# Attention with scores on 32-row strips and values as 32-column weights

**Profile.** The page is one execution under the profiler, slowest core; times in us unless marked ns, Lnnn a source line. Parts: engine busy times, 40 slices in busy tenths (PEclk is TensorE's granted clock), DMA queues, the critical chain, the costliest instruction groups (busy, mean ns, idle before and its releaser), DMA issues.

```text
span 2075.0 us, 32399 instructions
## 1 busy us (share of the span) xinstructions
PE 1890.8 (91%) x9724; PEld 1560.6 (75%) x9725; DVE 1000.1 (48%) x1641; ACT 676.9 (33%) x1437; POOL 326.2 (16%) x410
## 2 busy tenths in 40 slices
PE   8998999998998999999489999499989998999992
PEld 3897787876886888888367777388868777898971
DVE  2233554555455444555244555534355554545665
ACT  1210322233323323343122332344433233334441
POOL 0000000000040222222110110400000061434430
PEclk9999999999999999999779999699999999999995
DMA  7000000001023443535710001000050004545566
GB/s 306 0 0 0 1 0 0 0 1 41 1 92 142 153 152 106 192 147 187 261 48 1 0 0 41 1 1 0 1 208 1 0 1 124 188 145 174 198 210 228
DMA packets 75302, 173.89 MB, mean 84 GB/s; under 512 B 16192, under 2 KB 22496, under 8 KB 69600
## 3 DMA queue, kind: packets, MB, share of 16 engines
q1 hardware_dynamic: 63968, 141.45, 19.1%
q0 software_dynamic: 11264, 31.53, 4.5%
HBM read 150.87 MB, written 22.08 MB: 83 GB/s over the span
## 4 chain that ended last, share of the span: by engine, by line
PE 80%; DVE 10%; DMA 3%; issue 3%; ACT 2%; POOL 1%; DVEq 1%; SPq 1%; ACTq 0%; POOLq 0%
PE PS L577 31%; PE PS L878 16%; PE PS L898 9%; PE PS L840 8%; PE PS L581 5%; PE PS L635 5%; PE PS L690 4%; DVE R L1277 2%; DMA WC<-in_e_gu 1%; DVE SC L1408 1%; PE PS L589 1%; DVE SC L1340 1%; DVE XL L1415 1%; DVE WE L1603 1%; DVE stat L1260 1%
## 5 line engine op out<-in xcount | busy, mean ns | idle before, releaser
L878 PE MATMUL PS<-WE,XE 128*128 128x512 f32 (+1 forms) x1944 | 401.2, 364 | 8.7 <-DVE WE L1603 7.3
L878 PEld LDWEIGHTS PS<-WE,XE 128*128 128x128 f32 x1944 | 343.3, 191 | 51.0 <-issue 9.5
L577 PE MATMUL PS<-XH,GU 128*128 128x512 f32 x864 | 280.9, 394 | 12.8 <-DVE XL L1415 9.6
L581 PE MATMUL PS<-CST,SC 128*128 128x128 f32 (+1 forms) x1213 | 181.9, 287 | 81.9 <-DVE SC L1306 33.8
L581 PEld LDWEIGHTS PS<-CST,SC 128*128 128x128 f32 (+1 forms) x1213 | 150.8, 151 | 114.1 <-issue 52.6
L898 PE MATMUL PS<-WE,XE 128*128 128x512 f32 (+1 forms) x855 | 213.7, 401 | 13.3 <-DVE WE L1603 7.5
L1603 DVE TENSOR_TENSOR WE<-WC,WE 128x704 fp32r<-128x704 f32 (+2 forms) x144 | 191.6, 1371 | 65.7 <-ACT WE L1113 43.3
L840 PE MATMUL PS<-DN,HID 128*128 128x512 f32 x840 | 202.3, 390 | 3.4 <-DVE HID L1587 3.2
L577 PEld LDWEIGHTS PS<-XH,GU 128*128 128x128 f32 x864 | 164.3, 190 | 49.0 <-DVE XL L1415 9.9
L898 PEld LDWEIGHTS PS<-WE,XE 128*128 128x128 f32 (+1 forms) x855 | 157.4, 190 | 46.8 <-DVE WE L1603 8.2
L840 PEld LDWEIGHTS PS<-DN,HID 128*128 128x128 f32 x840 | 157.3, 188 | 37.5 <-DVE HID L1587 5.0
(11 more groups left out here) (201 smaller groups left out, 2269.8 us busy)
## 6 DMA issues: line engine op xcount, KB each, us to landing
WC<-in_e_gu SPq DMA_DIRECT2D x16, 2048.0 KB, 8.7
WC<-in_e_gu SPq DMA_DIRECT2D x32, 704.0 KB, 4.3
WC<-in_e_d SPq DMA_DIRECT2D x16, 1024.0 KB, 7.2
WC<-in_e_d SPq DMA_DIRECT2D x16, 512.0 KB, 4.1
WAB<-ytok SPq DMA_DIRECT2D x8, 1024.0 KB, 12.2
WAB<-in_s_w SPq DMA_DIRECT2D x1, 5632.0 KB, 16.6
WAB<-in_base_gu SPq DMA_DIRECT2D x1, 4096.0 KB, 23.0
xrows<-SC SPq DMA_DIRECT2D x16, 256.0 KB, 2.6
```

Of the source, the lines that this page charges most:

```text
L577: last = nc.tensor.matmul(out, lhsT, rhs, start=n == 0, stop=n == len(pairs) - 1)
L581: return nc.tensor.transpose(out, src, ident if ident_ is None else ident_)
L878: last = nc.tensor.matmul(PS[:, 2 * blk + part, 0:bw], lhsT, rhs, start=k == 0 and m == 0, stop=k == KC - 1 and m == 2)
```

**Old kernel.**

| what | before |
|---|---|
| median of 3 runs | 2073.22 us |
| span of the profiled execution | 2075.0 us |
| TensorE busy | 1890.8 us (91%) |
| TensorE weight loads busy | 1560.6 us (75%) |
| VectorE busy | 1000.1 us (48%) |
| ScalarE busy | 676.9 us (33%) |
| GpSimd busy | 326.2 us (16%) |
| chain of waits: share on TensorE | 80% |
| chain of waits: share on VectorE | 10% |

**Task.**

```python
q, k, v = (project(layernorm(x), w).reshape(b, s, 16, 32) for w in (Wq, Wk, Wv))
scores = einsum('bthd,bshd->bhts', q, k) * (1 / sqrt(32))
# second attention only: scores = where(causal, scores, -inf)
attn = softmax(scores, axis=-1)
ctx = einsum('bhts,bshd->bthd', attn, v)
x = x + ctx.reshape(b, s, 512) @ Wo + bo
```

**Modification.**

- The queries are kept once (qT), without zeroed copies. A score product contracts over one head's 32 partitions.
- A unit has four heads of two neighbouring groups and two of the four 32-row strips, instead of four heads of one group. Heads of one strip share a bank.
- The causal mask is put into the banks first, two heads by one product, and the scores are added to it.
- VectorE divides the exponentials by their sums before they are transposed (weights).
- In the value products 32 columns of the values are the weights and 128 queries move, so the context comes out with channels on the partitions. The division of the context, its transposes (context_flip) and their buffer go.

```diff
-        qz = WAB[:, 8192:12288].rearrange("p (g h n) -> p g h n", g=NG, h=HPG)
+        qT = chunks(WAB[:, 8192:9216])
...
+        def head(n, slot):
+            pair, rows = n % NG // 2, n % 2
+            return 2 * pair + slot % 2, 2 * rows + slot // 2
...
 # TensorE
                 def scores(b, n):
...
-                    for h in range(HPG):
-                        out = two_banks(n)[:, h, 0:w]
-                        last = nc.tensor.matmul(out, qz[:, g, h, P * t:P * t + P], kT[:, g, 0:w], start=True, stop=not causal_)
-                        if causal_:
-                            last = nc.tensor.matmul(out[:, P * t:P * t + P], identb[:, :], causalb[:, :], start=False, stop=True)
+                    if causal_:
+                        for r in range(2):
+                            nc.tensor.matmul(two_banks(n)[:, 2 * r:2 * r + 2, P * t:P * t + P], identb[:, :],
+                                             causalb[:, :].unsqueeze(1).to_broadcast([P, 2, P]), start=True, stop=False, skip_group_check=True)
+                    for h in range(2):
+                        for r in range(2):
+                            g, q = head(n, 2 * r + h)
+                            rows = slice(HD * q, HD * q + HD)
+                            last = nc.tensor.matmul(two_banks(n)[:, 2 * r + h, 0:w], qT[rows, g, P * t:P * t + P], kT[rows, g, 0:w],
+                                                    start=not causal_, stop=True, skip_group_check=causal_)
                     last.then_inc(s["s"], 1)
                 def flips(b, n):
-                    pe.wait_ge(s["e"], HEAD + 2 * NG * b + n + 1)
+                    pe.wait_ge(s["pn"], HEAD + 2 * NG * b + n + 1)
...
                 def mixes(b, n):
                     if g == 0:
-                        pe.wait_ge(s["cn"], HEAD + 2 * b + t)
+                        pe.wait_ge(s["cte"], HEAD + 2 * b + t)
                     for f in range(2):
                         pe.wait_ge(s["pt"], HEAD + 4 * NG * b + 2 * n + f + 1)
-                        for hh in range(2):
-                            c = HD * (HPG * g + 2 * f + hh)
-                            last = product(PS[:, 6, c:c + HD], [(PT[:, f, hh, j, :], V[:, j, c:c + HD])
-                                                                for j in range(keys(causal_, t))])
+                        for j in range(keys(causal_, t)):
+                            for hh in range(2):
+                                group, q = head(n, 2 * hh + f)
+                                c = HD * (HPG * group + q)
+                                last = nc.tensor.matmul(PS[HD * q:HD * q + HD, 6, P * group:P * group + P], V[:, j, c:c + HD],
+                                                        PT[:, f, hh, j, :], start=j == 0, stop=j == keys(causal_, t) - 1,
+                                                        tile_position=(0, HD * q))
...
                         if n == NG:
-                            context_flip(b, 0, nxt)
-                        if n == NG + 1:
-                            project(b, 0)
+                            project(b, 0, nxt)
 # ScalarE
                 def context_out(b, t):
-                    act.wait_ge(s["ct"], HEAD + 2 * b + t + 1)
-                    nc.scalar.activation(ctxT.rearrange("p k n -> p (k n)"), PS[:, 7, :], ACT.Copy).then_inc(s["cte"], 1)
+                    act.wait_ge(s["ctx"], HEAD + 2 * b + t + 1)
+                    act.wait_ge(s["y"], HEAD + 2 * b + t)
+                    nc.scalar.activation(ctxT.rearrange("p k n -> p (k n)"), PS[:, 6, :], ACT.Copy).then_inc(s["cte"], 1)
...
-                        if n == NG + 2:
+                        if n == NG + 1:
                             context_out(b, 0)
 # VectorE
                 def queries_out(b):
-                        v.scalar_tensor_tensor(qz[:, g, :, :], PS[:, g // 2, PIX * (g % 2):PIX * (g % 2) + PIX].unsqueeze(1).to_broadcast([P, HPG, PIX]),
-                                               small(A["qb"], g), headmask.unsqueeze(2).to_broadcast([P, HPG, PIX]),
-                                               ALU.add, ALU.mult).then_inc(s["qe"], 1)
+                        v.tensor_scalar(qT[:, g, :], PS[:, g // 2, PIX * (g % 2):PIX * (g % 2) + PIX], small(A["qb"], g), None,
+                                        ALU.add).then_inc(s["qe"], 1)
...
-                def context(b, t):
-                    c = slice(4 * NG * t, 4 * NG * t + 4 * NG)
-                    own(v.reciprocal(rinv[:, c], sums[:, c]))
-                    dve.wait_ge(s["ctx"], HEAD + 2 * b + t + 1)
-                    dve.wait_ge(s["ct"], HEAD + 2 * b + t)
-                    v.tensor_tensor(ctxn.rearrange("p (h d) -> p h d", h=HEADS), PS[:, 6, :].rearrange("p (h d) -> p h d", h=HEADS),
-                                    rinv[:, c].unsqueeze(2).to_broadcast([P, HEADS, HD]), ALU.mult).then_inc(s["cn"], 1)
+                def weights(b, n):
+                    w = P * keys(causal_, n // NG)
+                    dve.wait_ge(s["e"], HEAD + 2 * NG * b + n + 1)
+                    own(v.reciprocal(slots_of(rinv, n), slots_of(sums, n)))
+                    for h in range(HPG):
+                        g, q = head(n, h)
+                        c = HEADS * (n // NG) + HPG * g + q
+                        ins = v.tensor_scalar(PR[:, n % 2, h, 0:w], PR[:, n % 2, h, 0:w], rinv[:, c:c + 1], None, ALU.mult)
+                    ins.then_inc(s["pn"], 1)
...
                     for n in range(2 * NG):
                         flipped(b, n)
                         if n + 2 < 2 * NG:
                             tops(b, n + 2)
-                        if n == NG - 1:
-                            context(b, 0)
+                        if n + 1 < 2 * NG:
+                            weights(b, n + 1)
```

More of the change, by code:

```diff
@@ L184, in build @@
         V = chunks(XT[:, 2048:2048 + 2 * D], 2)
-        qz = WAB[:, 8192:12288].rearrange("p (g h n) -> p g h n", g=NG, h=HPG)
+        qT = chunks(WAB[:, 8192:9216])
         PR = SC[:, 0:2048].rearrange("p (u h n) -> p u h n", u=2, h=HPG)
         PT = SC[:, 2048:3072].rearrange("p (s h j n) -> p s h j n", s=2, h=2, j=2)
-        ctxn = SC[:, 3072:3584]
         ctxT = chunks(SC[:, 3584:4096])
@@ L265, in sems @@
             return {n: sem(f"{prefix}_{n}") for n in names.split()}
-        att = sems("att", "var rstd xn tp xnt qk qe ke v ve s nm e t pt ctx cn ct cte y d res")
+        att = sems("att", "var rstd xn tp xnt qk qe ke v ve s nm e pn t pt ctx cte y d res")
         lnp = sems("ln", "var rstd xn tp xnt low cols st")
@@ L313, in two_banks, with slots_of @@
             return PS[:, 2 * (n % 2):2 * (n % 2) + 2, :].rearrange("p b (h n) -> p (b h) n", h=2)
+        def head(n, slot):
+            pair, rows = n % NG // 2, n % 2
+            return 2 * pair + slot % 2, 2 * rows + slot // 2
+        def slots_of(ap, n):
+            pair, rows = n % NG // 2, n % 2
+            first = HEADS * (n // NG) + 2 * HPG * pair
+            both = ap[:, first:first + 2 * HPG].rearrange("p (h r) -> p r h", h=2)
+            return both[:, 2 * rows:2 * rows + 2, :]
         hidden_ps = {l: [PS[0:w, 4 + m, 0:(to - c) * P].rearrange("p (c n) -> p c n", n=P) for m, (w, c, to) in enumerate(EXP[l]["pieces"])]
@@ L680, in scores @@
                 def scores(b, n):
-                    t, g = n // NG, n % NG
+                    t = n // NG
                     if n == 0:
@@ L705, in flips @@
                                 last = flip(PS[:, 4 + f, PIX * hh + P * j:PIX * hh + P * j + P],
-                                            PR[:, n % 2, 2 * f + hh, P * j:P * j + P])
+                                            PR[:, n % 2, 2 * hh + f, P * j:P * j + P])
                         last.then_inc(s["t"], 1)
@@ L711, in mixes, with project @@
                     if g == 0:
-                        pe.wait_ge(s["cn"], HEAD + 2 * b + t)
+                        pe.wait_ge(s["cte"], HEAD + 2 * b + t)
                     for f in range(2):
                         pe.wait_ge(s["pt"], HEAD + 4 * NG * b + 2 * n + f + 1)
-                        for hh in range(2):
-                            c = HD * (HPG * g + 2 * f + hh)
-                            last = product(PS[:, 6, c:c + HD], [(PT[:, f, hh, j, :], V[:, j, c:c + HD])
-                                                                for j in range(keys(causal_, t))])
+                        for j in range(keys(causal_, t)):
[5 more added lines that the diff above has]
+                                                        tile_position=(0, HD * q))
                     if g == NG - 1:
                         last.then_inc(s["ctx"], 1)
-                def context_flip(b, t, nxt):
-                    pe.wait_ge(s["cn"], HEAD + 2 * b + t + 1)
+                def project(b, t, nxt):
+                    pe.wait_ge(s["cte"], HEAD + 2 * b + t + 1)
                     if t:
@@ L729, in context_flip @@
                         pe.wait_ge(s["res"], HEAD + 2 * b)
```

(21 more changed lines are left out.)

**After the run.** The kernel now needs 2.3% more time.

The kernel with the change takes 2125.05 us (median of 4 runs, 2118.76 to 2126.87) where the one before took 2075.39 us on the same chip: the ratio is 1.0227, with a 95% interval of 1.0205 to 1.0249. The change makes it slower by some 50 us.

The account below looks back on a forecast made before the run. VectorE was to set the pace in the attention stages; four unmasked and four masked images add 2 + 16 = 18 us, the lower clock 2 us, giving 2093 us against 2075, between 2064 and 2122.

Parts of the forecast that it names:

- TensorE's need falls to about 3.1 us a unit: Unmasked attention: overlapping row strips cut TensorE's work per unit from 4.7 us to about 3.1 us.
- VectorE takes over the pace, in a loop of 4.75 us a unit that is no longer than a unit before: Unmasked attention: VectorE's copies, maxima, reciprocal and scalings plus 0.55 us of waits make 4.75 us, against TensorE's 4.7.
- 2 us for a lower granted clock while TensorE waits: Whole kernel: 2 us added because TensorE's granted clock drops while it waits.
- the forecast had only 0.55 us in the loop: Attention loop: first transposes wait for the scalings and copies for the transposes, another 0.55 us.
- Unmasked images 2 us up in all, masked ones 16, so 18: Both attentions, four images each: unmasked near even to 1 us up, masked about 4 us an image; 18 us.
- the stretch that the forecast named (60 us of a masked image): Masked attention, an image's first units: VectorE already the gate, with TensorE busy 56.21 of 60 us.
- Projecting the first tile inside the loop costs 1.3 us: Attention loop: projecting the first tile there adds 1.3 us.
- The 1.5 us put down for semaphores and drains: Attention image: semaphores and drains add about 1.5 us.
- Half of the first two units' scores saved, 1.4 us: Start of an attention image: half of the first two units' scores are saved, 1.4 us.
- The rival, faster if the scalings run at 0.2 us each and overlap with the transposes' wait: Attention: unit about 4.1 us, 4 us off each unmasked image, masked even, kernel 2058 us; chance of faster 0.21.
- the 0.33 of the forecast: VectorE in the attention loop: one scaling of 128x256 estimated at 0.33 us.

**Why the prediction was wrong.**

The main cause of the +50 us is the loop in which TensorE and VectorE wait for each other, made by scaling the exponentials on VectorE ahead of the transposes, together with the fall of TensorE's clock while it runs. The clock is the larger part. With fillers, three whole-array products behind six of an image's eight units whose output nobody reads, the clock rose from 0.85 to 0.95 and from 0.77 to 0.93, and the kernel took 2093.14 us, 15.7 us above the kernel before instead of 49.7. With the reciprocals and scalings alone taken out (a single run, with other values), the two attentions took 247.8 and 272.4 us instead of 302.2 and 320.7.

Time and mean granted clock of the two attentions in every kernel that was run:

| kernel | unmasked attention | masked attention |
|---|---|---|
| before | 282.8 us, 0.96 | 288.8 us, 0.91 |
| whole change | 302.2 us, 0.85 | 320.7 us, 0.77 |
| row-tiled scores alone | 293.1 us, 0.87 | 294.7 us, 0.84 |
| scalings and 32-column values alone | 315.8 us, 0.90 | 316.5 us, 0.87 |
| whole change with fillers | 292.0 us, 0.95 | 296.7 us, 0.93 |
| whole change without scalings | 247.8 us, 0.96 | 272.4 us, 0.87 |
| row-tiled scores with fillers | 299.1 us, 0.93 | 309.8 us, 0.89 |
| before, with fillers | 309.0 us, 0.96 | 304.6 us, 0.95 |

- **TensorE's need falls to about 3.1 us a unit: right, but from 4.34 and not from 4.7 us.** The 4.7 was added up from the busy times of three groups, whose records overlap one another; in the timeline a unit before lasts 4.34 us. Four row-tiled scores take 1.06 us instead of 1.73, eight value products as 32-column weights 1.0 instead of 1.7 to 1.8 (all at full clock). The Trainium skill, "TensorEngine Tiling (Array Packing)", Key Properties, says that different tiles can load weights and multiply in parallel. This trace agrees, with four products of 256 columns in 1.06 us where they took 1.73 one after another.
- **VectorE takes over the pace, in a loop of 4.75 us a unit that is no longer than a unit before: right in kind, too short.** The VectorE terms were near (two copies 1.29, maxima and their scaling 1.4, reciprocal and four scalings 1.5 us). But the forecast let the copies end last before the maxima. The chain shows that it is TensorE's eight transposes and four scores, 1.09 us each, against 0.55 + 1.3 us for the copies. So the loop took 5.23 us at full clock, 0.89 us more than a unit before, where the forecast had it even. That the scores stand in the loop is VectorE's order: it took the maxima of a later unit first, while the exponentials to be scaled had been ready for 3.5 us.
- **"2 us for a lower granted clock while TensorE waits": the step that failed.** The 2 us rest on no row; the run with fillers shows at least 34 us. At half clock the two TensorE links of the loop grow from 2.18 to 4.0 us, so a unit takes 7.00 us: the very links of which the forecast had only 0.55 us in the loop are those that the clock doubles. In the first attention the mean clock of 0.85 over 302 us is 91 us at half speed (2 x 0.15 x 302), against 23 us before (2 x 0.04 x 283).
- **Unmasked images 2 us up in all, masked ones 16, so 18: wrong in both parts.** Without fillers the attentions were 19.4 and 31.9 us above those before. With fillers, at a clock near that of before, they were 9.2 and 7.9 us above. That this sum, 17 us, is near 18 is chance: the first is over four times its forecast and the second half of its own. Nor does the stretch that the forecast named (60 us of a masked image) show VectorE as the gate there: it has TensorE busy for 56.21 us and VectorE for 32.63. The waits do show it in part, since in the masked attention before TensorE waited 14 times for VectorE's copies, 10.9 us in all.
- **Projecting the first tile inside the loop costs 1.3 us: right.** The unit that holds it took 6.62 us, 1.39 more than the others at full clock. The 1.5 us put down for semaphores and drains rest on no row, and no run measured them by themselves.
- **Half of the first two units' scores saved, 1.4 us: too little.** The two units' eight products took 3.62 us before and 1.16 us with the change. The two units use different pairs of the four strips, and eight products over four strips took as long as four over two (1.13 us).
- **The rival, faster if the scalings run at 0.2 us each and overlap with the transposes' wait: neither held.** They ran at 0.28 us (four in 1.14 us), below the 0.33 of the forecast, but the transposes wait for the last one.

One more thing was hidden. The row-tiled scores by themselves, with no scaling on VectorE, took 2096.56 us against 2077.49 us before, although they shorten a unit from 4.34 to 3.88 us. There the mean clock of the first attention was 0.87, and it was near half in a stretch of 11 us (0.54) and at half in one of 16 us (0.50) in which TensorE was busy throughout. Two whole-array products behind seven of an image's eight units cost this kernel 20 us and the kernel before 42 us; so they gave back half by the clock, which went to 0.93. The Trainium skill, "TensorE: Matmul & The Clock Gate", "What's actually happening", says that the gate has two states, half and full, and goes by how busy the engine has been. The two states agree with this case: stretches of 5 us inside one image stand at 0.50 and at 1.00. "Busy" does not agree, if it means that matmuls are in progress: 16.00 us busy out of 16, and 0.50. Nor do the strips decide it alone, since with the whole change and no scalings the same attention stood at 0.96.

Left open: why the clock falls with one mix of products and waits and not with another, since the strips, the share of the transposes and the waits change together and the fillers change them too; and how the 50 us divide exactly between the loop and the clock, since the run with fillers bounds only the clock's part from below. Two remedies were not tried: VectorE's scalings ahead of the maxima of the later unit, which would take the scores and maxima out of this loop, and units with one head on each of the four strips.

**What to carry to other kernels.**

Before work is moved to an engine with free time, write down the loop that one unit's result runs through, engine by engine, and sum its links: an engine 50% busy can still set the pace. If links of it are on TensorE, sum them at half clock as well, since a loop that leaves TensorE waiting can go with that state, as here. Check, too, whether each link needs the one ahead of it or only stands behind it in an engine's order. And a saving by row strips should be priced with the clock of a run that has the strips, not with that of the kernel without them.

**What the runs showed of the hardware.**

- The granted clock fell with TensorE 11.53 of 12 us busy ahead of it and waits of at most 0.3 us, and in a later stretch it stood at half with TensorE 100% busy by its records (16.00 of 16 us, clock 0.50), in units with 32-row scores. The stage's mean was 0.87. With the scores over 128 partitions it stood at 0.96, and so it did with the strips, values as 32-column weights and no scalings.
- More work made a kernel faster: three unread products behind six of an image's eight units took it from 49.7 to 15.7 us above the kernel before, at 2093.14 us.
- Two row strips in turn cut four float32 products of 256 columns from 1.73 to 1.06 us, weight loads included, and four strips cut eight of them from 3.62 to 1.16 us. Eight products of two neighbouring units (two records each), before and with the change:

```profile
286.82 3.62 PE L690 MATMUL PS<-XT,WAB 128*128 128x256 f32 x16
```

```profile
295.83 1.16 PE L708 MATMUL PS<-XT,WAB 32*128 32x256 f32 x16
```
